# Selective scan: softplus of the next slot through PSUM, dt*u on GpSimd, one 734-column state product per state

**Trace summary.** One profiled execution on the slowest core, in us unless ns is written; L12 is line 12 of the kernel. 1 busy time (PEld: TensorE's weight loads), 2 busy tenths in 40 slices (PEclk: granted clock), 3 DMA queues, 4 the chain that ended last, 5 costly groups with the idle time before them and its releaser, 6 DMA issues. The chain is left out here.

```text
span 1964.3 us, 19309 instructions
## 1 busy us (share of the span) xinstructions
PE 1520.4 (77%) x5412; PEld 848.3 (43%) x5412; DVE 1398.1 (71%) x1836; ACT 843.4 (43%) x1603; POOL 968.6 (49%) x946
## 2 busy tenths in 40 slices
PE   8777777777777788777777777777859969999959
PEld 4433343333333344334333333333433328569732
DVE  1339999999999973499999999999445462831156
ACT  0564444444444425644444444444234433511124
POOL 0007887878877870378788788878500010000000
PEclk9988888888888898888888888888979986997679
DMA  6013333333333310233333333333200000001000
GB/s 251 1 37 89 90 91 88 92 87 90 90 89 86 93 54 1 71 89 91 88 90 90 89 89 90 89 86 92 66 1 0 1 1 1 1 1 40 0 1 24
DMA packets 84350, 123.64 MB, mean 63 GB/s; under 512 B 10585, under 2 KB 83033, under 8 KB 83289
## 3 DMA queue, kind: packets, MB, share of 16 engines
q1 hardware_dynamic: 84251, 122.49, 22.7%
HBM read 120.20 MB, written 2.25 MB: 62 GB/s over the span
## 5 line engine op out<-in xcount | busy, mean ns | idle before, releaser
L882 ACT ACTIVATE psum<-big,mw 128x367 f32<-128x367 f32 x768 | 430.5, 566 | 476.5 <-DVE big L1169 472.5
L437 PE MATMUL psum<-big,cst 128*128 128x367 f32 x768 | 328.7, 540 | 83.1 <-POOL big L338 65.1
L1169 DVE TENSOR_TENSOR_SCAN big<-psum,big 128x367 f32<-128x367 f32 x432 | 388.8, 937 | 0.2
L338 POOL TENSOR_TENSOR big<-big,hn 128x367 f32<-128x367 f32 x256 | 236.1, 941 | 123.2 <-PE psum L437 80.9
L437 PE MATMUL psum<-nb,cst 128*128 128x367 f32 x768 | 296.4, 511 | 0.1
L425 PE MATMUL psum<-big,cst 128*128 128x367 f32 x288 | 138.3, 566 | 162.4 <-DVE big L1126 162.4
L437 PEld LDWEIGHTS psum<-big,cst 128*128 128x128 f32 x768 | 155.6, 216 | 242.0 <-POOL big L338 137.3
L338 POOL TENSOR_TENSOR nb<-big,hn 128x367 f32<-128x367 f32 x256 | 237.7, 950 | 28.3 <-PE psum L437 21.0
L326 POOL TENSOR_TENSOR hn<-big,hn 128x734 f32<-128x734 f32 x84 | 132.4, 1576 | 226.6 <-DVE big L1112 226.6
L1169 DVE TENSOR_TENSOR_SCAN big<-psum,big,hn 128x367 f32<-128x367 f32 x224 | 215.9, 964 | 3.0 <-ACT psum L882 1.6
L437 PEld LDWEIGHTS psum<-nb,cst 128*128 128x128 f32 x768 | 157.4, 207 | 108.9 <-issue 20.1
(11 more groups left out here) (221 smaller groups left out, 2203.3 us busy)
## 6 DMA issues: line engine op xcount, KB each, us to landing
hn<-bc_rows SPq DMA_DIRECT2D x424, 183.5 KB, 3.1
big<-bc_rows SPq DMA_DIRECT2D x128, 183.5 KB, 3.0
big<-in_x SPq DMA_DIRECT2D x4, 2176.0 KB, 18.4
mw<-in_mw SPq DMA_DIRECT2D x2, 852.0 KB, 17.8
big<-in_e SPq DMA_DIRECT2D x1, 1682.5 KB, 7.1
big<-in_e SPq DMA_DIRECT2D x1, 1364.0 KB, 7.1
out_h<-H SPq DMA_DIRECT2D x6, 183.5 KB, 1.9
big<-in_inp SPq DMA_DIRECT2D x1, 1024.0 KB, 16.4
```

Source lines behind the costliest of these rows:

```text
L338: nc.gpsimd.tensor_tensor(prod[j % 4], HB[:, j, :], csb[g % 6], ALU.mult).then_inc(hc_done, 1)
L437: nc.tensor.matmul(bank(half), ident, prod[j % 4], start=(n == 0), stop=(n == NS - 1)).then_inc(y_acc, 1)
L882: nc.scalar.activation(decay_bank(j), dt_[S % 2][:, half * TC:(half + 1) * TC], ACT.Exp, scale=col(l, M_A + half * NS + n)).then_inc(da_re ...
L1169: nc.vector.tensor_tensor_scan(HB[:, j, :], decay_bank(j), driven[:, half * TC:(half + 1) * TC], 0.0 if first else HB[:, j, TC - 1:TC], AL ...
```

**Timings so far.**

| | value |
|---|---|
| median of 3 runs | 1963.39 us (1962.41 to 1963.68) |
| the profiled execution's own time | 1966.16 us |
| its span in the trace | 1964.3 us |
| PE busy | 1520.4 us (77%) |
| DVE busy | 1398.1 us (71%) |
| POOL busy | 968.6 us (49%) |
| ACT busy | 843.4 us (43%) |
| granted PE clock, mean | 0.872 |

**Computes.**

```python
dt = softplus(einsum('btr,dr->btd', dt_r, dtproj_w) + dtproj_b)
A = -exp(A_log)
dA = exp(dt[..., None] * A)
dBu = (dt * u)[..., None] * Bm[:, :, None, :]
def step(h, inp):
    dA_t, dBu_t, C_t = inp
    h = dA_t * h + dBu_t
    return (h, einsum('bdn,bn->bd', h, C_t))
y = scan(step, ...) + u * Dp
y = y * silu(gate)
```

**Modification.** The softplus pieces on VectorE are rewritten so that each reads one operand from PSUM: ScalarE writes the square, the Ln and the Relu of a slot to two PSUM banks (`pre2`), which leaves three banks for decays in place of four. ScalarE's softplus pieces from Abs on become 734 columns wide, once per slot in place of twice. The product dt*u moves from VectorE to GpSimd, after state 12's product. GpSimd's product of state and C becomes one instruction of 734 columns per state in place of two of 367, with waits for both halves. TensorE's pieces of the next slot move from states 0, 3, 4 to states 0, 1, 1, while ScalarE's copy between them (piece 0) stays at state 3; VectorE's pieces move from scans 19, 24, 26, 28 to scans 16, 20, 24, and the gating of the slot before from scan 4 to scan 5.

```diff
-PD = 4
+PD = 3
...
-GATE_AT = 4
-PE_PIECE_AT = (0, 3, 4)
-ACT_PIECE_AT = (3, 5, 6, 5, 6, 6, 7, 7, 8, 8, 9, 11, 11)
-DVE_PIECE_AT = (19, 24, 26, 28)
+GATE_AT, DTU_AT = 5, 12
+PE_PIECE_AT = (0, 1, 1)
+ACT_PIECE_AT = (3, 5, 5, 6, 6, 7, 7, 10, 12)
+DVE_PIECE_AT = (16, 20, 24)
...
-        prod = [scan_buffer(TC) for _ in range(2)]
+        prod = [scan_buffer(UW)]
...
-        prod += [nb[:, 2 * TC:3 * TC], nb[:, 8 * TC:9 * TC]]
+        prod += [nb[:, 0:UW]]
...
+        def wide(v):
+            return v.rearrange("p (h t) -> p h t", h=2)
+
+        pre2 = psum[:, 3072:4096].rearrange("p (h t) -> p h t", h=2)[:, :, 0:TC]
...
         def scan_pool(pool, l):
 
+            def step(S):
+                pool.wait_ge(pre_dve, PD * (S + 1))
+                at = (S % SLOTS) * UW
+                nc.gpsimd.tensor_tensor(dtu[S % 2], dt_[S % 2], U[:, at:at + UW],
+                                        ALU.mult).then_inc(dtu_done, 1)
+
+            pool.wait_ge(silu_done, 48 * (l + 1) + 4)
+            step(SLOTS * l)
             for s in range(SLOTS):
...
-                            pool.wait_ge(pre_dve, PD * S + 4)
+                            pool.wait_ge(dtu_done, S + 1)
...
-                    for half in range(2):
-                        j = 2 * n + half
-                        if 32 * S + j >= 4:
-                            pool.wait_ge(y_acc, 32 * S + j - 3)
-                        pool.wait_ge(scanned, 32 * S + j + 1)
-                        nc.gpsimd.tensor_tensor(prod[j % 4], HB[:, j, :], csb[g % 6],
-                                                ALU.mult).then_inc(hc_done, 1)
+                    j = 2 * n
+                    if 32 * S + j >= 4:
+                        pool.wait_ge(y_acc, 32 * S + j - 2)
+                    pool.wait_ge(scanned, 32 * S + j + 2)
+                    nc.gpsimd.tensor_tensor(
+                        wide(prod[n % 2]), HB[:, j:j + 2, :],
+                        csb[g % 6].unsqueeze(1).broadcast_to([128, 2, TC]),
+                        ALU.mult).then_inc(hc_done, 2)
+                    if n == DTU_AT and s + 1 < SLOTS:
+                        step(S + 1)
...
-            if S > 0 or piece > 0:
-                pe.wait_ge(pre_act, 3 * S + piece)
+            if piece > 0:
+                pe.wait_ge(pre_act, 3 * S + 1)
+            elif S > 0:
+                pe.wait_ge(pre_dve, PD * S)
...
                 last = nc.tensor.matmul(
-                    bank(7), mw[l][:, W_DT + 128 * (piece - 1):W_DT + 128 * piece], ssm[S % 3],
+                    bank(8 - piece), mw[l][:, W_DT + 128 * (piece - 1):W_DT + 128 * piece],
+                    ssm[S % 3],
...
-                    if n in PE_PIECE_AT and s + 1 < SLOTS:
-                        pre_pe(pe, l, s + 1, PE_PIECE_AT.index(n))
+                    for piece, at in enumerate(PE_PIECE_AT):
+                        if at == n and s + 1 < SLOTS:
+                            pre_pe(pe, l, s + 1, piece)
...
             elif piece < 3:
+                half = piece - 1
                 act.wait_ge(pre_mm, 3 * S + piece + 1)
-                nc.scalar.activation(xdt[:, cols], bank(7), ACT.Identity,
+                nc.scalar.activation(xdt[:, half * TC:(half + 1) * TC], bank(7 - half),
+                                     ACT.Identity,
                                      bias=col(l, M_DTB + half)).then_inc(pre_act, 1)
-            elif piece < 5:
-                act.wait_ge(pre_act, 3 * S + half + 2)
-                nc.scalar.activation(spl[:, cols], xdt[:, cols], ACT.Abs).then_inc(sp_abs, 1)
-            elif piece < 7:
-
-                act.wait_ge(sp_abs, 2 * S + half + 1)
-                nc.scalar.activation(spl[:, cols], spl[:, cols], ACT.Exp, scale=-1.0,
+            elif piece == 3:
+                act.wait_ge(pre_act, 3 * S + 3)
+                nc.scalar.activation(spl, xdt, ACT.Abs).then_inc(sp_abs, 1)
+            elif piece == 4:
+
+                act.wait_ge(sp_abs, S + 1)
+                nc.scalar.activation(spl, spl, ACT.Exp, scale=-1.0,
                                      bias=vec[:, V_LNA:V_LNA + 1]).then_inc(sp_exp, 1)
-            elif piece < 9:
-
-                act.wait_ge(sp_exp, 2 * S + half + 1)
-                nc.scalar.activation(dt_[q][:, cols], spl[:, cols], ACT.Square,
+            elif piece == 5:
+
+                act.wait_ge(sp_exp, S + 1)
+                nc.scalar.activation(pre2, wide(spl), ACT.Square,
                                      bias=ringc[:, 29:30]).then_inc(sp_sq, 1)
-            elif piece < 11:
-
-                nc.scalar.activation(dtu[q][:, cols], spl[:, cols], ACT.Relu,
-                                     bias=vec[:, V_CUT:V_CUT + 1])
+            elif piece == 6:
+
+                if S >= 2:
+                    act.wait_ge(pool_dbu, NP * (S - 1))
+                    act.wait_ge(dbu_done, NV * (S - 1))
+                nc.scalar.activation(dtu[q], spl, ACT.Relu,
+                                     bias=vec[:, V_CUT:V_CUT + 1]).then_inc(sp_mask, 1)
+            elif piece == 7:
+
+                act.wait_ge(pre_dve, PD * S + 1)
+                nc.scalar.activation(pre2, wide(spl), ACT.Ln, bias=1.0,
+                                     scale=1.0 / LEAD).then_inc(sp_ln, 1)
             else:
 
-                act.wait_ge(pre_dve, PD * S + 1)
-                nc.scalar.activation(spl[:, cols], spl[:, cols], ACT.Ln, bias=1.0,
-                                     scale=1.0 / LEAD).then_inc(sp_ln, 1)
+                act.wait_ge(pre_dve, PD * S + 2)
+                nc.scalar.activation(pre2, wide(xdt), ACT.Relu).then_inc(sp_relu, 1)
...
-            return bank(3 + j % 4)
+            return bank(3 + j % 3)
...
-                act.wait_ge(scanned, 32 * S + j - 3)
-            nc.scalar.activation(decay_bank(j), dt_[S % 2][:, half * TC:(half + 1) * TC], ACT.Exp,
+            if 32 * S + j >= 3:
+                act.wait_ge(scanned, 32 * S + j - 2)
+            nc.scalar.activation(decay_bank(32 * S + j), dt_[S % 2][:, half * TC:(half + 1) * TC], ACT.Exp,
...
-                dve.wait_ge(sp_sq, 2 * S + 2)
-                nc.vector.scalar_tensor_tensor(dt_[q], dt_[q], 1.0 / LEAD - 0.0625 / LEAD ** 4, spl,
-                                               ALU.add, ALU.mult).then_inc(pre_dve, 1)
+                dve.wait_ge(sp_sq, S + 1)
+                nc.vector.scalar_tensor_tensor(wide(dt_[q]), pre2, 1.0 / LEAD - 0.0625 / LEAD ** 4,
+                                               wide(spl), ALU.add, ALU.mult).then_inc(pre_dve, 1)
             elif piece == 1:
 
 
-                nc.vector.copy_predicated(dt_[q], dtu[q].bitcast(mybir.dt.int32),
-                                          spl).then_inc(pre_dve, 1)
-            elif piece == 2:
+                nc.vector.copy_predicated(wide(dt_[q]), wide(dtu[q].bitcast(mybir.dt.int32)),
+                                          pre2).then_inc(pre_dve, 1)
+            else:
+                dve.wait_ge(sp_relu, S + 1)
                 dve.wait_ge(pre_dve, PD * S + 2)
-                nc.vector.scalar_tensor_tensor(dt_[q], xdt, 0.0, dt_[q], ALU.max,
-                                               ALU.add).then_inc(pre_dve, 1)
-            else:
-                dve.wait_ge(pre_dve, PD * S + 3)
-                nc.vector.tensor_tensor(dtu[q], dt_[q], U[:, slot * UW:(slot + 1) * UW],
-                                        ALU.mult).then_inc(pre_dve, 1)
+                nc.vector.tensor_tensor(wide(dt_[q]), pre2, wide(dt_[q]),
+                                        ALU.add).then_inc(pre_dve, 1)
...
-                dve.wait_ge(pre_dve, PD * S + 4)
+                dve.wait_ge(dtu_done, S + 1)
...
+                        dve.wait_ge(sp_ln, S + 2)
+                        dve.wait_ge(sp_mask, S + 2)
```

More of the change, by code:

```diff
@@ L209, in fusion_program @@
                              "sp_exp", "sp_ln"))
-        sp_abs = sem("sp_abs")
+        sp_abs, sp_mask, dtu_done = sem("sp_abs"), sem("sp_mask"), sem("dtu_done")
+        sp_relu = sem("sp_relu")
         spare = sem("spare")
@@ L436, in sum_state @@
                     pe.wait_ge(gated, 2 * S + half - 1)
-                nc.tensor.matmul(bank(half), ident, prod[j % 4], start=(n == 0),
+                nc.tensor.matmul(bank(half), ident, prod[n % 2][:, half * TC:(half + 1) * TC], start=(n == 0),
                                  stop=(n == NS - 1)).then_inc(y_acc, 1)
@@ L834, in pre_act_piece @@
             q = S % 2
-            half = (piece + 1) % 2
-            cols = slice(half * TC, (half + 1) * TC)
             if piece == 0:
@@ L1143, in scan_dve @@
                 if piece == 1:
-                    dve.wait_ge(sp_ln, 2 * (SLOTS * l) + 2)
+                    dve.wait_ge(sp_ln, SLOTS * l + 1)
+                    dve.wait_ge(sp_mask, SLOTS * l + 1)
                     nc.vector.memset(ringc[:, 31:32], 0.0).then_inc(spare, 1)
@@ L1156, in scan_dve @@
                     if j == DVE_PIECE_AT[1] and s + 1 < SLOTS:
-                        dve.wait_ge(sp_ln, 2 * (S + 2))
```

(4 more changed lines are left out.)

**Outcome.** New time over old: 0.9549, so faster.

The changed kernel takes 1873.89 us (median of 4 runs, 1872.44 to 1878.21) against 1963.39 us before: ratio 0.9549, 95% interval 0.9532 to 0.9565 (both medians are of 4 runs). It is 89.5 us faster, where 147 us were forecast, and the time lies 9 us above the stated range.

The account below looks back on a forecast made before the run. The prediction took VectorE to bound the scan stages, at 49.2 us per slot. Saving 7.07 us in 22 slots gave 156 us, and coupling cost 9 us: 1963 - 156 + 9 = 1816 us, between 1775 and 1865.

Parts of the forecast that it names:

- VectorE's removed work, 7.07 us per slot: VectorE in the scan stages: first softplus step saves 5.28 us, L1108 0.54, dt*u 1.25, together 7.07 us per slot.
- Over 5 us of the first softplus step are a wait for something that GpSimd holds, and one operand in PSUM ends it: VectorE's L1099, with two SBUF operands: 6.18 us, 0.92 at its fastest; one operand in PSUM makes it 0.90.
- Coupling between the engines costs 0.4 us per slot net, 9 us in all: Slot's start and scan 20: TensorE's pieces wait for ScalarE's, VectorE for a wide Ln; 0.4 us per slot, 9 us.
- 22 slots gain: The 7.07 us saving counts for 22 slots prepared inside the loop, two being prepared ahead of it: 156 us.
- GpSimd, at 38.9 us of work per slot, fits: GpSimd's 16 products, 7 driven inputs and one dt*u take 38.9 us beside a 42.1 us VectorE slot, 3 us spare.
- the counted parts: Parts of VectorE's forecast saving per slot: dt*u leaving VectorE, 1.25 us, and the shorter L1108 step, 0.54 us.

**Why the prediction was right in its mechanism and wrong in its size.**

**Measured:** 1873.9 us against 1963.4, 89.5 us faster; forecast were 147 us faster, 1816 us.

- *VectorE's removed work, 7.07 us per slot.* Right: in ten slots its busy time fell from 459.45 to 388.75 us, 7.07 per slot. The first softplus step alone went from 6.18 to 0.90 us. That the hundredths agree is luck: the predicated copy gained 0.37 us for which nothing was counted, and other instructions got as much slower. With TensorE's pieces and the gate in their old places the same work fell by 7.47 us per slot.
- *Over 5 us of the first softplus step are a wait for something that GpSimd holds, and one operand in PSUM ends it.* Right, but not the only way to end it. With two SBUF operands put back in that step the changed kernel took 1862.8 us, with GpSimd's product of state and C as two instructions of 367 columns again (narrow) 1867.9 us, with both 1933.3 us, and only then was the step long (5.54 us). Either part removes the wait; beside the other it adds nothing. In the kernel before, the wide product (one of 734 columns) alone gave 79.5 us (1882.8 us). The forecast put no price on it. The Trainium skill ("SBUF — State Buffer", section "Who interferes with whom") says that a VectorE instruction with two SBUF inputs contends with a GpSimd instruction that reads SBUF, and one with a single SBUF input does not. The traces agree: beside the same narrow products, the step took 0.90 us with one SBUF input and 5.54 us with two. The same page of the Trainium skill (section "SBUF: two separate sides") also says that the loser is blocked for the whole of the other's instruction. Here the traces differ: the step was blocked for several in a row, 5.38 us in one instance, while GpSimd's instructions took 0.8 to 1.6 us each.
- *Coupling between the engines costs 0.4 us per slot net, 9 us in all.* This is the step that failed. VectorE's idle time rose by 2.31 us per slot in layer 0 (3.47 to 5.78), about 47 us over the 20 slots measured in both layers. The chain was named (TensorE's pieces of the next slot at state 1 wait for ScalarE's copy at state 3, which delays the last sum, the gating of the slot before and GpSimd's products; and scan 20 waits for a wide Ln), but it was sized far too small: 1.7 us per slot before the gate (16.7 us in ten slots), about 1.2 before scan 8 and those behind it (14.8 us in ten slots, of which 2.9 stay when the pieces and the gate stand in their old places), and 0.5 for the Ln (4.9 us). Against these stands a wait for TensorE's copies of B that shrank by 1.5 us per slot (32.0 to 17.2 us). That the gate after scan 5 in place of 4 itself holds TensorE was not in the forecast.
- *22 slots gain.* In this kernel ten slots of each layer gained 94.2 us together, (494.19-446.55) + (493.66-447.08), while the spans differ by 92.7 us. So the two other prepared slots and the rest of the kernel gained nothing, where 14 us (2 times 7.07) were counted. The count itself was sound: with TensorE's pieces and the gate in their old places the 20 slots gained 171.2 us and the span 186.2, 15 us more. These 14 us of the miss belong to the same coupling.
- *GpSimd, at 38.9 us of work per slot, fits.* Right: it worked 37.5 us per slot, and with the pieces and the gate in their old places the slot took 40.8 us beside the same GpSimd work. With half of GpSimd's driven inputs left out, 4.7 us of its work per slot, the slot fell by only 0.4 us.

**The main cause of the outcome.** Most of the gain of 89.5 us is the end of the 5 us wait that a VectorE instruction with two SBUF operands had behind a stream of narrow GpSimd products: undoing both of its cures (the PSUM operand of the first softplus step and the wide products) costs 59 us. The rest, with dt*u off VectorE (1.25 us per slot) and the shorter last softplus step (0.54 us) as the counted parts, was not undone by itself. What is missing from the forecast was eaten by the new places of TensorE's pieces of the next slot (at states 1 and 1 in place of 3 and 4) and of the gate (scan 5 in place of 4): with only these put back the same kernel took 1774.4 us, 99 us less and under the 1816 us forecast, and VectorE's idle time fell from 5.78 to 2.34 us per slot. The three decay banks and the wide ScalarE pieces, which stood in that kernel too, can therefore hold up little. With TensorE's pieces alone moved to state 3 it took 1847.6 us, with the gate back too 1785.7 us.

**Open.** Why VectorE loses its turn for GpSimd's whole backlog in some instances and takes it at the next instruction in others isn't shown. With narrow products the first softplus step lost it in 22 of 22 slots (kernel before), in 19 with the step after scan 16, and in 16 in the changed kernel with both cures undone; with wide products in the kernel before in 2. Nor is it shown why only this step met the long wait in the kernel before, as the other steps with two SBUF operands took 1.25 to 1.44 us. That VectorE's wait for TensorE's copies of B halved (32.0 to 17.2 us in ten slots) is measured, but not its reason. TensorE's mean clock does not go with it: in the kernel before with wide products the clock rose from 0.87 to 0.92 and the wait stayed at 30.0 us, and in the changed kernel with both cures undone the clock was at 0.91 and the wait 15.6 us.

**What to carry to other kernels.**

Where engines work in program order, an instruction moved ahead of its input holds everything behind it: before moving a piece, look at which state its producer stands, and which buffer (here the bank of sums) stays locked until a consumer runs. Such waits want a price of their own, worked out from the timeline of the stage, before the sum is made: the gate moved by one scan was worth 62 us here (with TensorE's pieces at state 3), about as much as the contention that the change set out to remove. And when two parts of a change can each end the same wait, one is enough: undo them one at a time and together.

**What the runs showed of the hardware.**

- A VectorE instruction with two SBUF operands waited for a whole backlog of GpSimd: 6.18 us in the median where it takes 0.92 with GpSimd idle, and 1.36 us in the changed kernel beside products twice as wide. All 59 long instances ended 0.77 to 0.79 us after GpSimd's unbroken stream did; the short ones took at most 1.56 us. With one operand in PSUM it took 0.90 us beside the same stream.
- The profile counts that wait as busy time of VectorE: of the 45.9 us per slot for which it looked busy in the kernel before, over 5 were the wait. The longest duration beside the shortest of the same line shows it.
- TensorE's granted clock over ten slots rose from 0.87 to 0.98 of full speed when its 5 us idle times went (the longest before its copies of B is 5.1 us before and 2.2 after). In the kernel before, two matmuls behind such an idle time took 1.59 us at a granted clock of 0.50 (417.0 to 418.6 us), against 0.78 us at 1.00 (400 to 403 us), about the ratio of the clock's two levels, 1.2 and 2.4 GHz:

```profile
402.24 0.78 PE L425 MATMUL psum<-hn,cst 128*128 128x367 f32 x2
...
417.03 1.59 PE L425 MATMUL psum<-hn,cst 128*128 128x367 f32 x2 [5.11 <-DVE big L1126]
```

The Trainium skill ("TensorE: Matmul & The Clock Gate", section "Part 1: The HAM clock gate") describes a clock that falls when TensorE idles; these rows agree.
